# Attention pass of a four-layer graph network: target scores and exponentials in two parts, single-pass products

## The edit

The numbers that go through the narrow products are split. Each target score and shift is stored as a rounded part (a write to an f32r tile) and the remainder, so that a row of the table has 32 numbers and not 16. The spreading product is f32r and gives both parts, and a new tensor_reduce on VectorE adds them. ScalarE computes each exponential twice, once rounded into an f32r tile and once in f32, and a new VectorE subtraction makes the remainder. The narrow product is f32r over 18 columns, and the finishing stage adds the two halves in a small f32 product that replaces a transpose. The wide products stay f32. Some tiles change places between SBUF areas.

```diff
@@ begin
                     mark(nc.vector.tensor_copy(trows[:, :, 0:HEADS], ht))
+                    mark(nc.vector.tensor_tensor(trows[:, :, TW:TW + HEADS], ht, trows[:, :, 0:HEADS].bitcast(F32), ALU.subtract))
...
-                    nc.vector.tensor_copy(trows[:, :, HEADS:], shift[:]).then_inc(g.agg_ready.sem, 1)
+                    link(nc.vector.tensor_copy(trows[:, :, HEADS:TW], shift[:]))
+                    nc.vector.tensor_tensor(trows[:, :, TW + HEADS:2 * TW], shift[:], trows[:, :, HEADS:TW].bitcast(F32), ALU.subtract).then_inc(g.agg_ready.sem, 1)
@@ att_pass, vector
-                        e = ps[:, EB + h % 2, 0:ER * 2 * HEADS].rearrange("p (c k) -> p c k", c=ER)
+                        parts = ps[:, EB + h % 2, 0:ER * 2 * TW].rearrange("p (c w k) -> p c k w", c=ER, w=2)
+                        e = both_parts[:, h % 2]
...
+                        nc.vector.tensor_reduce(e, parts, X, ALU.add).then_inc(g.chain.sem, 1)
+                        wait_chain(dve, 5 * m + 1)
...
+                        lot = slice(ER * h, ER * h + ER)
+                        nc.vector.tensor_tensor(narrow[:, lot, EX:EX + HEADS], msg[:, lot, D:AROW], narrow[:, lot, 0:HEADS].bitcast(F32), ALU.subtract)
@@ att_pass, scalar
-                        nc.scalar.activation(msg[:, ER * h:ER * h + ER, D:AROW], sc[:, h % 2, 2], ACT.Exp).then_inc(g.gate_done.sem, 1)
+                        nc.scalar.activation(narrow[:, lot, 0:HEADS], sc[:, h % 2, 2], ACT.Exp)
+                        nc.scalar.activation(msg[:, lot, D:AROW], sc[:, h % 2, 2], ACT.Exp).then_inc(g.gate_done.sem, 1)
@@ att_pass, tensor
-                            pe.wait_ge(g.chain.sem, g.chain.at(4 * (m - 1)))
+                            pe.wait_ge(g.chain.sem, g.chain.at(5 * (m - 2) + 1))
                         for j in range(ER):
-                            mm = nc.tensor.matmul(ps[:, EB + h % 2, 2 * HEADS * j:2 * HEADS * (j + 1)], hotT[:, ER * h + j, :], tgt[:, ER * h + j, :], start=True, stop=True)
+                            mm = nc.tensor.matmul(ps[:, EB + h % 2, 2 * TW * j:2 * TW * (j + 1)], hotT[:, ER * h + j, :],
+                                                  tgt[:, ER * h + j, :].bitcast(F32R), start=True, stop=True)
...
-                            nc.tensor.matmul(ps[0:EX, bank, KD * EC:KD * EC + EC], msg[:, s, D:D + EX], hot[:, s, :], start=True, stop=True).then_inc(g.agg_ready.sem, 1)
+                            nc.tensor.matmul(ps[0:2 * EX, bank, KD * EC:KD * EC + EC], narrow[:, s, :], hot[:, s, :], start=True, stop=True).then_inc(g.agg_ready.sem, 1)
@@ turn_back
-                mm = nc.tensor.transpose(ps[0:P, j, D:D + EX], stage[0:EX, j, KD * P:KD * P + P], ident[0:EX, 0:EX])
+            mm = nc.tensor.matmul(ps[0:P, j, D:D + EX], stage[0:2 * EX, j, KD * P:KD * P + P], both, start=True, stop=True)
```

More of the change, by code:

```diff
@@ L41 @@
 EX = HEADS + 1
+TW = 2 * HEADS
+NOWHERE = -float(2 ** 100)
 RUN = NCH
@@ L224, in build_in @@
     t_att = dram("t_att", [N, AROW])
-    t_tgt = dram("t_tgt", [N + EC, 2 * HEADS])
+    t_tgt = dram("t_tgt", [N + EC, 2 * TW])
     t_row = dram("t_row", [N, D])
@@ L562, in body @@
                             last.then_inc(g.act_step.sem, 1)
-                            last = nc.scalar.copy(stage[0:EX, j, KD * P:KD * P + P], feat[0:EX, KD:KD + 1, bass.ds(P * n, P)].rearrange("p a t -> p (a t)"))
+                            last = nc.scalar.copy(stage[0:2 * EX, j, KD * P:KD * P + P], feat[0:2 * EX, KD:KD + 1, bass.ds(P * n, P)].rearrange("p a t -> p (a t)"))
                         last.then_inc(g.staged.sem, 1)
@@ L635, in zeros_wide, with begin @@
         return zeros[:].unsqueeze(1).to_broadcast([128, CW // ZC, ZC])
-    def begin(hst, own, shift, top, zeros, sums):
+    def begin(own, shift, top, zeros, sums):
         XR = 5
@@ L644, in begin @@
         LOTS_X = NT // XR
-        hs, ht = hst[:, :, 0:HEADS], hst[:, :, HEADS:2 * HEADS]
         mean2, diff, m2, var, sd, rstd, mean = (small[:, k, :] for k in range(7))
@@ L662, in begin @@
             rows = sb("ap_rows", [P, RING, AW], F32, c)
-            trows = sb("as_rows", [P, NT, 2 * HEADS], F32, c)
-            spare = sb("as_spare", [EC, 2 * HEADS], F32, c)
+            trows = sb("as_rows", [P, NT, 2 * TW], F32R, c)
+            spare = sb("as_spare", [EC, 2 * TW], F32, c)
+            hst = sb("hst", [P, NT, 2 * HEADS], F32, c)
+            hs, ht = hst[:, :, 0:HEADS], hst[:, :, HEADS:2 * HEADS]
             count = [0]
@@ L772, in _ @@
                     mark(nc.vector.tensor_copy(trows[:, :, 0:HEADS], ht))
-                    mark(nc.vector.memset(spare[:, 0:HEADS], -1e30))
+                    mark(nc.vector.memset(spare[:, 0:HEADS], NOWHERE))
                     link(nc.vector.memset(spare[:, HEADS:], 0.0))
+                    mark(nc.vector.tensor_tensor(trows[:, :, TW:TW + HEADS], ht, trows[:, :, 0:HEADS].bitcast(F32), ALU.subtract))
                     nc.vector.tensor_tensor(top[0:LASTP, 0, :], top[0:LASTP, 0, :], hs[0:LASTP, NT - 1, :], ALU.max).then_inc(g.turned.sem, 1)
@@ L830, in _ @@
                     sp.wait_ge(g.agg_ready.sem, g.agg_ready.at(1))
-                    sp.dma_start(t_tgt[0:P * (NT - 1), :].rearrange("(t p) k -> p t k", p=P), trows[:, 0:NT - 1, :]).then_inc(g.targets_stored.sem, 16)
-                    sp.dma_start(t_tgt[P * (NT - 1):REAL, :], trows[0:LASTP, NT - 1, :]).then_inc(g.targets_stored.sem, 16)
+                    sp.dma_start(t_tgt[0:P * (NT - 1), :].rearrange("(t p) k -> p t k", p=P), trows[:, 0:NT - 1, :].bitcast(F32)).then_inc(g.targets_stored.sem, 16)
+                    sp.dma_start(t_tgt[P * (NT - 1):REAL, :], trows[0:LASTP, NT - 1, :].bitcast(F32)).then_inc(g.targets_stored.sem, 16)
                     sp.dma_start(t_tgt[REAL:REAL + EC, :], spare[:]).then_inc(g.targets_stored.sem, 16)
@@ L890, in steps, with att_pass @@
                     f(n + l, (n + l) // ring, (n + l) % ring, n + l < ring)
-    def att_pass(own, hst, shift, top, sums, zeros):
+    def att_pass(own, shift, top, sums, zeros):
         LOTS = AL
@@ L896, in att_pass, with trow @@
             R = LOTS * ER
-            rows = sb("ag_rows", [EC, R, AROW], F32, c)
-            msg = sb("ag_msg", [EC, R, AROW + 1], F32, c)
+            msg = sb("ag_msg", [EC, R, AROW], F32, c)
+            narrow = sb("ag_narrow", [EC, R, 2 * EX], F32R, c)
             cut = Carver(featT[:].rearrange("p k n -> p (k n)"))
[L900 to L903, removed]
+            rows = cut.take(EC, R * AROW).rearrange("p (r d) -> p r d", r=R)
+            hot = sb("ag_hot", [EC, R, EC], F32R, c)
+            hotT = sb("ag_hotT", [128, R, EC], F32R, c)
+            tgt = sb("ag_tgt", [128, R, 2 * TW], F32, c)
+            trow_held = sb("ag_trow", [128, LOTS - 1, ER * EC], F32, c)
+            def trow(h):
+                return trow_held[:, h, :] if h < LOTS - 1 else stage[:, RING - 1, :]
+            both_parts = cut.take(128, 2 * ER * TW).rearrange("p (b c k) -> p b c k", b=2, c=ER)
             sc = cut.take(128, 2 * 3 * ER * HEADS).rearrange("p (b v c h) -> p b v c h", b=2, v=3, c=ER)
@@ L909, in att_pass @@
             LOOP_WRITES = NL // LOTS + 1
+            SETUP = 4
             def first_of_round(i):
@@ L923, in body @@
                             sp.wait_ge(g.evicted.sem, g.evicted.at(m - LOTS + 1))
-                        sp.dma_start(trow[:, h, :], t_flat[bass.ds(ER * EC * m, ER * EC)].partition_broadcast(128)).then_inc(row_in[h].sem, 16)
+                        sp.dma_start(trow(h), t_flat[bass.ds(ER * EC * m, ER * EC)].partition_broadcast(128)).then_inc(row_in[h].sem, 16)
                         if not first:
@@ L946, in _ @@
                     nc.vector.memset(ps[:, AB:AB + BANKS, KD * EC:(KD + 1) * EC], 0.0).then_inc(g.added.sem, 1)
-                    nc.vector.memset(msg[:, :, AROW:AROW + 1], 1.0).then_inc(g.added.sem, 1)
+                    nc.vector.memset(narrow[:, :, HEADS:EX].bitcast(F32), 1.0).then_inc(g.added.sem, 1)
+                    nc.vector.memset(narrow[:, :, 2 * EX - 1:2 * EX].bitcast(F32), 0.0).then_inc(g.added.sem, 1)
                     nc.vector.memset(high[:], -3e38).then_inc(g.added.sem, 1)
-                    dve.wait_ge(g.added.sem, g.added.at(3))
+                    dve.wait_ge(g.added.sem, g.added.at(SETUP))
                     def scores(m, i, h, first):
                         lot = slice(ER * h, ER * h + ER)
-                        e = ps[:, EB + h % 2, 0:ER * 2 * HEADS].rearrange("p (c k) -> p c k", c=ER)
+                        parts = ps[:, EB + h % 2, 0:ER * 2 * TW].rearrange("p (c w k) -> p c k w", c=ER, w=2)
+                        e = both_parts[:, h % 2]
                         now = sc[:, h % 2]
@@ L960, in scores @@
                         nc.vector.tensor_tensor(now[:, 0], e[:, :, 0:HEADS], rows[:, lot, D:AROW], ALU.add).then_inc(g.chain.sem, 1)
-                        wait_chain(dve, 4 * m + 1)
+                        wait_chain(dve, 5 * m + 2)
```

(50 more changed lines are left out.)

## The computation

```python
h_prime = (x @ W + b).reshape(n, K, F_OUT)        # K = 8 heads, F_OUT = 32
h_src = jnp.sum(h_prime * a_src, axis=2)
h_trg = jnp.sum(h_prime * a_trg, axis=2)
e = h_src[src] + h_trg[trg]
e = jax.nn.leaky_relu(e, negative_slope=0.2)
e = e - jnp.max(e)
exp_e = jnp.exp(e)
denom = jax.ops.segment_sum(exp_e, trg, num_segments=n)
alpha = exp_e / (denom[trg] + 1e-10)
msg = h_prime[src] * alpha[:, :, None]
out = jax.ops.segment_sum(msg, trg, num_segments=n)
```

## Baseline

| what | us |
|---|---|
| median of 3 runs | 4542.22 (4536.57 to 4546.24) |
| span of the profiled execution | 4528.2 |
| TensorE busy, matmuls | 3398.2 |
| VectorE busy | 2037.4 |
| ScalarE busy | 1546.8 |
| GpSimd busy | 2322.5 |

### Profiler output for the unedited kernel

The page is one execution under the profiler, slowest core; times in us unless marked ns, Lnnn a source line. Parts: engine busy times, 40 slices in busy tenths (PEclk is TensorE's granted clock), DMA queues, the critical chain, the costliest instruction groups (busy, mean ns, idle before and its releaser), DMA issues. The chain is left out here.

```text
span 4528.2 us, 63030 instructions
## 1 busy us (share of the span) xinstructions
PE 3398.2 (75%) x18888; PEld 2727.4 (60%) x18888; DVE 2037.4 (45%) x5783; ACT 1546.8 (34%) x4091; POOL 2322.5 (51%) x2298
## 2 busy tenths in 40 slices
PE   3777887614396777774577199999778999998796
PEld 3555555412164555553466199998436888887696
DVE  4666555650144444342422311113445777777523
ACT  3554555310132222221322122222125666665432
POOL 3454555447405565554466543442336877875153
PEclk7788888756697887786789599999789999999698
DMA  6765555100005666661355377775549999997476
GB/s 188 217 168 149 153 159 146 53 22 3 0 24 191 223 226 212 205 219 49 94 166 157 101 243 246 248 235 165 142 150 244 268 261 268 266 265 188 136 214 206
DMA packets 491983, 777.53 MB, mean 172 GB/s; under 512 B 154330, under 2 KB 296995, under 8 KB 491395
## 3 DMA queue, kind: packets, MB, share of 16 engines
q1 hardware_dynamic: 359986, 498.14, 35.0%
q0 software_dynamic: 122608, 266.94, 23.8%
q10 hardware_dynamic: 9056, 8.43, 0.6%
HBM read 599.88 MB, written 173.38 MB: 171 GB/s over the span
## 5 line engine op out<-in xcount | busy, mean ns | idle before, releaser
L875 POOL DMA_INDIRECT sum_rows<-t_row,src_i x416 | 394.5, 948 | 441.1 <-POOLq L2144 161.2
L875 POOL DMA_INDIRECT ag_rows<-t_att,src_i x416 | 401.2, 964 | 372.9 <-DVE ag_msg L986 253.8
L1746 POOL DMA_INDIRECT eg_early<-t_edge,src_i x312 | 486.6, 1560 | 167.0 <-issue 90.2
L286 POOL DMA_INDIRECT t_cells<-times_seen,cell x416 | 405.5, 975 | 263.9 <-issue 126.7
L1066 PE MATMUL ps<-featT,ag_msg 128*128 128x128 f32 x1664 | 365.6, 353 | 131.8 <-issue 117.8
L1794 PE MATMUL ps<-eg_w,eg_rT 128*128 128x256 f32 x1664 | 434.4, 384 | 0.0
L1066 PEld LDWEIGHTS ps<-featT,ag_msg 128*128 128x128 f32 x1664 | 275.4, 236 | 232.2 <-issue 187.7
L1114 PE MATMUL ps<-sum_w1g,sum_eaT 64*128 64x256 f32 x1248 | 242.0, 521 | 203.7 <-ACT sum_kept L1158 117.8
L1473 PE MATMUL ps<-cv_cells,cv_high 128*128 128x384 f32 (+2 forms) x1200 | 323.2, 350 | 91.4 <-DMA cv_cells<-t_cells 91.4
L972 DVE TENSOR_TENSOR att_sums<-att_sums,ps 128x384 f32 x416 | 228.6, 550 | 310.7 <-remote 128.9
L1177 DVE TENSOR_TENSOR featT<-featT,ps 128x256 f32 x416 | 175.3, 421 | 401.4 <-remote 230.1
(11 more groups left out here) (446 smaller groups left out, 6746.8 us busy)
## 6 DMA issues: line engine op xcount, KB each, us to landing
cv_cells<-t_cells SPq DMA_DIRECT2D x225, 384.0 KB
t_pre<-sum_kept SPq DMA_DIRECT2D x156, 512.0 KB
eg_early<-t_pre SPq DMA_DIRECT2D x156, 512.0 KB
t_cells<-zeros SPq DMA_DIRECT2D x21, 1664.0 KB
cv_cells<-t_cells SPq DMA_DIRECT2D x75, 448.0 KB
xn<-in_L_ffn_W SPq DMA_DIRECT2D x57, 512.0 KB
xn<-in_L_ffn_expert_w SPq DMA_DIRECT2D x110, 256.0 KB
ag_trow<-t_dst SPq DMA_DIRECT2D x104, 256.0 KB
```

The lines of the kernel that those rows point to most:

```text
L286: nc.gpsimd.indirect_dma_start(out=t_cells, out_offset=bass.IndirectOffsetOnAxis(ap=cell[:, c:c + 1], axis=0), in_=times_seen[:, c:c + 1], ...
L875: nc.gpsimd.indirect_dma_start(out=rows[:, j, :], out_offset=None, in_=table, in_offset=bass.IndirectOffsetOnAxis(ap=src_i[:, n:n + 1], ax ...
L1746: nc.gpsimd.indirect_dma_start(out=early[:, q % ES, n % 2, :], out_offset=None, in_=t_edge, in_offset=bass.IndirectOffsetOnAxis(ap=src_i[: ...
```

## A guess before measuring

The prediction took VectorE's waits for its own written-out code to set the attention pass's pace. It summed 4542 + 13 (added VectorE work) + 3 (code and stage ends, less shorter TensorE waits) = 4558 us, range 4490 to 4600 us.

## Measured

Faster: a run takes 1.5% less time than it did.

The changed kernel takes 4471.88 us (median of 4 runs, 4465.27 to 4477.21); the kernel before 4539.4 us (median of 4, 4528.35 to 4546.24). The ratio is 0.9849, 95% interval 0.9825 to 0.9872: faster by 1.5%, some 68 us, and under the 4490 us at which the predicted range began.

The account below looks back on a forecast made before the run.

Parts of the forecast that it names:

- 1.: Attention pass: pace is not TensorE's; VectorE, idle 5.98 us near 500 us, waits for its own written-out code, about every second lot.
- 2.: Attention pass: removed passes of narrow and spreading products, say 1.5 us a lot, fall mostly into TensorE's idle time.
- 3.: Attention pass: VectorE's added reduction and subtraction, 0.4 us a lot, 42 us in 104 lots, cost 0.3 x 42 = 13 us.
- code and stage ends: More fetched code and longer stage start and finish: a few us, less a few for shorter TensorE waits; net 3 us.
- The estimate of three tenths of the added work: Sort steps raised VectorE's busy time from 3.9 to 4.6 us a lot, the lot by 0.2 us: about 0.3 of the addition.
- The strongest route to the other side: TensorE, slow after pauses, holds VectorE back more, or shorter code speeds fetches: 0.5 us a lot, 4490 us; faster: chance 0.27.

## Looking back

### Why the prediction was wrong

The main cause of the gain: putting the narrow and the spreading products in one pass let TensorE keep further ahead of VectorE, so that the product signals which come about six microseconds late, once in about two lots of four chunks, find VectorE with work in hand. Its waits of over 1.2 us before an add fell from 264 us (283 us in a second profile) to 173 us. The lateness itself belongs to GpSimd's gathers: with these replaced by plain loads from fixed places, the kernel before took 4384 us and every signal came within 15 ns of its product's record. With both products put back into two passes and everything else of the change kept, the kernel took 4536 us, 1.0002 of the time before; with them in one pass 4472 us.

The prediction said slower, 4558 us, by three steps.

1. That the pace was not TensorE's, because VectorE idled with TensorE's product "long there", and that this was a wait for its own written-out code. This step failed, and the sign with it. The idle time was a wait on the semaphore of the narrow product. Near 500 us the record of the product had ended at 499.6 us, and its signal came at 505.8 us. The end of a matmul's record was taken for the moment at which its result can be used. The records of the sequencer (a semaphore wait of up to 6720 ns ahead of the add) were there to be read before.

2. That the removed passes would fall into TensorE's idle time. This followed from the first step and was wrong as well. TensorE's idle time of 3.49 us after its last product was the other side of the same wait, VectorE waiting for the signal and TensorE for the next message. What the shorter products changed lay behind it, in the catching up: at the lower clock 1.68 us from chunk to chunk became 1.07 us. The size of the cut was off too: 1.5 us a lot was removed on paper, but TensorE's matmuls were busy for 602.8 us of the pass before and 495.7 us after, 1.03 us a lot less, as the granted clock fell from 0.81 to 0.62. The gain was 0.4 us a lot against one profile of the kernel before and 0.6 us against the other. So even the cut that was made did not pass through whole, and a further one gave next to nothing: with half of the wide products left out on top, the kernel took 4465 us, only 7 us less in a single execution.

3. That the additions to VectorE, a reduction and a subtraction in each lot, cost 13 us, and code and stage ends 3 us. The additions themselves were sized well: 0.4 us a lot was forecast, 0.47 us measured. Their cost was put a little too high: the kernel with all additions and no single pass took 1.0002 of the time before (0.9986 to 1.0018), between 6 us less and 8 us more. The estimate of three tenths of the added work, taken from stretches with and without steps of a sort on VectorE, pointed the right way: work put where VectorE would have waited anyway was nearly free.

The strongest route to the other side, TensorE catching up slowly after each pause and so holding VectorE back, came true as far as it went: it had TensorE's part but not the late signals, without which a longer lead would have nothing to cover. It was priced at 0.5 us a lot and 4490 us and given too small a chance; 0.4 to 0.6 us a lot and 4472 us were measured. The range began 18 us too high.

### What to carry to other kernels

When an engine idles although the matmul that it needs has ended in the trace, look at the semaphore: compare when the signal was raised with when the record ended, and do not fill the gap with another cause. When a signal is late now and then, shortening the producer paid here until it was about three chunks ahead and then stopped paying, so ask how far ahead it runs and not how busy it is. And put the whole kernel back except for the one thing that is meant to gain: that run priced the additions and the gain in one go.

### What the runs showed of the hardware

- While GpSimd issued indirect gathers, the signals of finished f32 and f32r matmuls could come six microseconds late, in bursts 0.07 to 0.09 us apart, mostly 1.1 to 1.9 us after the last gather of a run of 8; with the gathers replaced by SyncE's plain loads the median from record's end to add was 0.19 us. SyncE's own register instructions were slow at times too: with gathers some took 0.7 us in place of 0.03 to 0.04 us, without them none did. Whether the two have one cause was not tried. The two fences are the kernel before (200 to 780 us) and the one without gathers (200 to 700 us); the columns are least, median and longest ns.

```profile
L928 SPq FUSED_REGOPS  x313: 3/37/707, 204.4 to 779.2; - x157
```

```profile
L931 SPq FUSED_REGOPS  x332: 37/37/43, 202.7 to 691.6; - x166
```

- One f32r pass of the narrow product is not half of its two f32 records: 420 ns to 2 x 317 ns, and these are means over both clock levels, granted at 0.62 in the pass after and 0.81 before, of records that overlap in a pair. From product to product at the same, lower clock the chunk went from 1.68 to 1.07 us: 0.34 us between the start of the wide products and that of the narrow one (1.15 to 0.81 us), 0.27 us from there to the next wide one (0.53 to 0.26 us).
- With less work for TensorE the granted clock of the attention pass was lower: 0.81 before, 0.62 after, 0.50 with half of the wide products left out as well. The stretch of 200 to 700 us had 0.61 in the changed kernel and 0.82 with nothing but its two kinds of products put back into f32.
